# Self attention in a chain of sublayers: head tables on the key and value side, tokens on partitions, unrolled over 16 tiles

**Trace summary.** One profiled execution on the slowest core, in us unless ns is written; L12 is line 12 of the kernel. 1 busy time (PEld: TensorE's weight loads), 2 busy tenths in 40 slices (PEclk: granted clock), 3 DMA queues, 4 the chain that ended last, 5 costly groups with the idle time before them and its releaser, 6 DMA issues. The chain is left out here.

```text
span 3654.3 us, 61676 instructions
## 1 busy us (share of the span) xinstructions
PE 3048.4 (83%) x19143; PEld 2490.4 (68%) x19143; DVE 2081.3 (57%) x4471; ACT 1681.5 (46%) x3850; POOL 1114.5 (30%) x1049
## 2 busy tenths in 40 slices
PE   5999999796269999668888888888758896896998
PEld 3999996686146666457767677677527754775887
DVE  3555552576643333265666656656448846874776
ACT  3666663111012222145656556556447735762332
POOL 2111110000233333243534434343118715760110
PEclk8999997766579999889999999999879997997999
DMA  1111110000046666511111111111000000000000
GB/s 51 32 32 35 32 32 9 10 0 17 20 140 201 196 199 199 181 58 42 57 43 50 49 43 56 43 50 38 30 0 1 1 1 1 1 1 18 26 22 32
DMA packets 112770, 187.21 MB, mean 51 GB/s; under 512 B 19155, under 2 KB 73750, under 8 KB 112038
## 3 DMA queue, kind: packets, MB, share of 16 engines
q1 hardware_dynamic: 93332, 128.95, 11.2%
q0 software_dynamic: 15360, 48.25, 4.7%
q10 hardware_dynamic: 3986, 8.83, 0.6%
HBM read 147.21 MB, written 38.70 MB: 51 GB/s over the span
## 5 line engine op out<-in xcount | busy, mean ns | idle before, releaser
L2535 POOL TENSOR_TENSOR mamba_scan_inp<-mamba_dtu,mamba_scan_b_all 128x512 f32<-128x512 f32 x256 | 319.9, 1273 | 104.9 <-ACT mamba_scan_b_all L2552 51.1
L2660 DVE TENSOR_TENSOR_SCAN mamba_scan_h<-mamba_scan_dec,mamba_scan_inp 128x512 f32<-128x512 f32 x256 | 298.2, 1207 | 30.4 <-ACT mamba_scan_dec L2559 27.6
L1814 PE MATMUL cross_ps_s<-cross_kv_t,cross_q_keys 128*128 128x290 f32 x1536 | 255.9, 309 | 24.3 <-ACT cross_kv_t L1994 17.7
L711 POOL DMA_INDIRECT chosen_rows<-table,top_slots x192 | 181.7, 946 | 284.6 <-DVE chosen_y L821 243.5
L1814 PEld LDWEIGHTS cross_ps_s<-cross_kv_t,cross_q_keys 128*128 128x128 f32 x1536 | 222.6, 192 | 57.8 <-issue 21.6
L1848 PE MATMUL cross_ps_z<-cross_probs_t,cross_kv 128*128 128x512 f32 x768 | 234.3, 434 | 0.0
L361 PE MATMUL moe_experts_pair<-moe_experts_x,moe_experts_wgu 128*128 128x512 f32 x816 | 199.3, 394 | 15.7 <-POOL moe_experts_wd L337 15.7
L2559 ACT ACTIVATE mamba_scan_dec<-mamba_dt,mamba_decay 128x496 f32<-128x496 f32 x256 | 173.2, 679 | 80.7 <-DVE mamba_scan_h L2660 80.7
L821 DVE TENSOR_SCALAR chosen_y<-chosen_ps_y,chosen_rows 128x256 f32<-128x256 f32 x192 | 81.1, 478 | 208.9 <-PE chosen_ps_y L751 208.9
L1304 POOL TENSOR_TENSOR cross_in_q_own<-cross_Q,cross_in_own 128x512 f32<-128x512 f32 x64 | 67.1, 1049 | 432.0 <-DVE cross_in_q L1499 432.0
L2605 PE MATMUL mamba_scan_ps_y<-ident,mamba_scan_weighed 128*128 128x128 f32 x1536 | 196.6, 279 | 0.0
(11 more groups left out here) (333 smaller groups left out, 7332.5 us busy)
## 6 DMA issues: line engine op xcount, KB each, us to landing
chosen_wgu<-in_L_ffn_up SPq DMA_DIRECT2D x64, 384.0 KB, 3.7
y_rows<-chosen_y SPq DMA_DIRECT2D x64, 384.0 KB, 2.4
cross_in_ctx_t<-in_ctx_t SPq DMA_DIRECT2D x64, 257.0 KB, 2.6
cross_raw<-in_ctx SPq DMA_DIRECT2D x64, 256.0 KB, 2.8
cross_kv_tail<-tail_parts SPq DMA_DIRECT2D x64, 99.0 KB
chosen_wd<-in_L_ffn_down SPq DMA_DIRECT2D x64, 96.0 KB
tail_parts<-cross_latent_parts SPq DMA_DIRECT2D x48, 128.0 KB
moe_experts_wgu<-in_L_ffn_up SPq DMA_DIRECT2D x17, 256.0 KB, 2.6
```

Source lines behind the costliest of these rows:

```text
L711: nc.gpsimd.indirect_dma_start(rows[e % 4][:, r, :], None, table[:, :], bass.IndirectOffsetOnAxis(ap=slots[:, e, r:r + 1], axis=0)).then_i ...
L1814: last = nc.tensor.matmul(ps_s[:, g % 2, 0:COLS], q_keys[a][:, c, s4, g * P:(g + 1) * P], kv_t[s2][b][:, c, :], start=(c == 0 and a + b == 0),
L2535: nc.gpsimd.tensor_tensor(inp[c][:, :], dtu[:, c, q * NQ:(q + 1) * NQ], b_all[s][:, :], ALU.mult).then_inc(fed, 1)
L2660: v.tensor_tensor_scan(h[s][c][:, :], dec[c % 2][:, :], inp[c][:, :], 0.0, ALU.mult, ALU.add).then_inc(scanned, 1)
```

**Timings so far.**

| what | value |
|---|---|
| time, median of 3 runs | 3662.61 us (3660.77 to 3663.02) |
| time of the profiled execution | 3656.07 us |
| its span | 3654.3 us, mean granted TensorE clock 0.897 |
| whole span: TensorE matmul / VectorE / ScalarE busy | 3048.4 / 2081.3 / 1681.5 us |
| the stage: first projection to last add | 671.98 to 889.02 us |
| start of the second mask of a tile to that of the last (14 turns) | 690.73 to 867.66 us |

**Computes.**

```python
x = x + _L0_xattn_ref(_layernorm(x, axis=-1), ctx_1024, ctx_1024, ...)
x = x + _L0_attn_ref(_layernorm(x, axis=-1), L0_attn_W_kqv)          # the stage at hand
x = x + _L0_ffn_ref(_layernorm(x, axis=-1), ...)
...
def _L0_attn_ref(x, W_kqv):            # x: B 64, S 32, E 256; H 16, D 16
    kqv = jnp.einsum('bse,fe->bsf', x, W_kqv)
    k, q, v = jnp.split(kqv, 3, axis=-1)
    ...                                # to heads: B, H, S, D
    score = jnp.einsum('bhqd,bhkd->bhqk', q, k) / scale + bias[None]   # scale 16
    score = jnp.where(causal[None, None], score, -jnp.inf)
    attn = jax.nn.softmax(score, axis=-1)
    out = jnp.einsum('bhqk,bhkd->bhqd', attn, v)
    return out.transpose(0, 2, 1, 3).reshape(B, S, E)
```

**Patch.** The tables move from the queries to the keys and values. A head's rows are kept in a key table of four heads (k_own), the queries are used as they come, and each score matmul takes 64 rows, 32 queries as weights and 128 columns of (four heads, key); scores lie with the token on the partition and (head, key) along the row. Values are projected with the key's head of four on the partitions, and ScalarE copies them into a table (v_own) with one block for each head of four and zeros elsewhere, which GpSimd writes once for five buffers. The product with the turned probabilities then lies by token like X, so one add of 128 x 256 serves a tile. The copy of XT is gone. Loops are unrolled in the program, and the stages of a tile stand three turns apart: in one turn the engines project and score tile j+3, take the exponential of j+2, normalise and turn j, and multiply and add j-1. The values' product shares a PSUM bank with the queries' and is made after ScalarE has copied these. The bias is loaded in four transfers, to a layout by token.

Lines taken out are those of the function above and are left out here:

```diff
--- before.py
+++ after.py
@@ -907,212 +907,219 @@
     HD = D // HEADS
...
+    RUN = 4
+    HALF_ROWS = RUN * HD
+    VB = 5
+    SH = 3
     with Space(nc, "self") as sp:
         w = sp.sb("w", [P, KT, 3 * D])
...
+        bias = sp.sb("bias", [P, HEADS, SEQ])
+        own = sp.sb("own", [P, RUN])
+        q_t = [sp.sb(f"q_t{s}", [P, KT, P]) for s in range(2)]
+        k_own = [sp.sb(f"k_own{s}", [P, KT, BPT, RUN, SEQ]) for s in range(2)]
+        v_own = [sp.sb(f"v_own{s}", [P, BPT, GROUPS, RUN, HD]) for s in range(VB)]
+        soft = sp.sb("soft", [P, HEADS, SEQ])
+        shifted = [sp.sb(f"shifted{s}", [P, HEADS, SEQ]) for s in range(SH)]
+        probs = [sp.sb(f"probs{s}", [P, HEADS, SEQ]) for s in range(2)]
+        probs_t = [sp.sb(f"probs_t{s}", [P, GROUPS, P]) for s in range(2)]
+        row = sp.sb("row", [P, 3, HEADS])
+        ps_qv = [sp.ps(f"ps_qv{s}", [P, 2, D]) for s in range(2)]
+        ps_k = [sp.ps(f"ps_k{s}", [P, BANK]) for s in range(2)]
+        ps_s = sp.ps("ps_s", [P, 2, BANK])
         ps_t = sp.ps("ps_t", [P, GROUPS, P])
...
+        ps_o = sp.ps("ps_o", [P, BANK])
+        names = ("loaded", "own_loaded", "bias_loaded", "zeroed", "k_made", "q_made", "v_made", "k_masked", "q_copied", "v_acc", "v_copied", "scored",
+                 "biased", "maxed", "shifts", "exps", "summed", "inverted", "normed", "turned", "t_copied", "attended", "added")
+        S = {n: sp.sem(n) for n in names}
         with sp.block() as block:
             @block.sync
             def _(sync):
...
+                sync.dma_start(w[:, :, :], A["L0_attn_w"]).then_inc(S["loaded"], 16)
+                for r in range(2):
+                    part = slice(r * HALF_ROWS, (r + 1) * HALF_ROWS)
+                    sync.dma_start(own[part, :], A["own16"][part, r * RUN:(r + 1) * RUN]).then_inc(S["own_loaded"], 16)
+                for b in range(BPT):
+                    sync.dma_start(bias[b * SEQ:(b + 1) * SEQ, :, :].rearrange("q (g h) k -> q g h k", h=RUN),
+                                   A["alibi"].rearrange("(h q) g k -> q g h k", q=SEQ)).then_inc(S["bias_loaded"], 16)
             @block.gpsimd
             def _(pool):
...
+                for s in range(VB):
+                    nc.gpsimd.memset(v_own[s][:, :, :, :, :], 0.0).then_inc(S["zeroed"], 1)
             @block.tensor
             def _(pe):
...
+                pe.wait_ge(S["loaded"], 16)
+                def project(t):
+                    cols = slice(t * P, (t + 1) * P)
+                    if t >= 2:
+                        pe.wait_ge(S["k_masked"], KT * (t - 1))
+                    for m in range(KT):
                         for c in range(KT):
...
+                            last = nc.tensor.matmul(ps_k[t % 2][:, m * P:(m + 1) * P], w[:, c, m * P:(m + 1) * P],
+                                                    XT[:, c, cols], start=(c == 0), stop=(c == KT - 1))
+                    last.then_inc(S["k_made"], 1)
+                    if t >= 2:
+                        pe.wait_ge(S["q_copied"], t - 1)
+                        pe.wait_ge(S["v_copied"], t - 1)
+                    for m in range(KT):
+                        for c in range(KT):
+                            last = nc.tensor.matmul(ps_qv[t % 2][:, 0, m * P:(m + 1) * P], w[:, c, D + m * P:D + (m + 1) * P],
+                                                    XT[:, c, cols], start=(c == 0), stop=(c == KT - 1))
+                    last.then_inc(S["q_made"], 1)
+                    pe.wait_ge(S["q_copied"], t + 1)
                     for b in range(BPT):
...
+                        for h in range(RUN):
+                            for c in range(KT):
+                                last = nc.tensor.matmul(
+                                    ps_qv[t % 2][h * SEQ:(h + 1) * SEQ, 1, b * GROUPS * HD:(b + 1) * GROUPS * HD],
+                                    XT[:, c, t * P + b * SEQ:t * P + (b + 1) * SEQ],
+                                    w[:, c, 2 * D:3 * D].rearrange("p (g h d) -> p h g d", g=GROUPS, h=RUN)[:, h, :, :],
+                                    start=(c == 0), stop=(c == KT - 1))
+                    last.then_inc(S["v_made"], 1)
+                def turn(t):
+                    pe.wait_ge(S["normed"], t + 1)
+                    if t >= 1:
+                        pe.wait_ge(S["t_copied"], t)
                     for g in range(GROUPS):
...
+                        last = nc.tensor.transpose(ps_t[:, g, :],
+                                                   probs[t % 2][:, g * RUN:(g + 1) * RUN, :].rearrange("p h k -> p (h k)"), ident[:, :])
+                    last.then_inc(S["turned"], 1)
+                def attend(t):
+                    pe.wait_ge(S["t_copied"], t + 1)
+                    pe.wait_ge(S["v_copied"], t + 1)
+                    if t >= 1:
+                        pe.wait_ge(S["added"], t)
                     for g in range(GROUPS):
                         for b in range(BPT):
...
+                            rows = slice(b * SEQ, (b + 1) * SEQ)
+                            last = nc.tensor.matmul(ps_o[rows, g * RUN * HD:(g + 1) * RUN * HD], probs_t[t % 2][:, g, rows],
+                                                    v_own[t % VB][:, b, g, :, :].rearrange("p h d -> p (h d)"), start=True, stop=True)
+                    last.then_inc(S["attended"], 1)
+                def score(t):
+                    pe.wait_ge(S["k_masked"], KT * (t + 1))
+                    pe.wait_ge(S["q_copied"], t + 1)
+                    if t >= 1:
+                        pe.wait_ge(S["biased"], t)
+                    for c in range(KT):
+                        for b in range(BPT):
+                            for r in range(2):
+                                part = slice(r * HALF_ROWS, (r + 1) * HALF_ROWS)
+                                last = nc.tensor.matmul(
+                                    ps_s[b * SEQ:(b + 1) * SEQ, r, c * P:(c + 1) * P],
+                                    q_t[t % 2][part, c, b * SEQ:(b + 1) * SEQ],
+                                    k_own[t % 2][part, c, b, :, :].rearrange("p h k -> p (h k)"), start=True, stop=True)
+                    last.then_inc(S["scored"], 1)
+                for j in range(-3, TILES + 1):
+                    if j + 3 < TILES:
+                        project(j + 3)
+                    if 0 <= j < TILES:
+                        turn(j)
+                    if 1 <= j:
+                        attend(j - 1)
+                    if j + 3 < TILES:
+                        score(j + 3)
             @block.scalar
             def _(act):
...
+                def exp(t):
+                    act.wait_ge(S["shifts"], t + 1)
+                    nc.scalar.activation(shifted[t % SH][:, :, :], shifted[t % SH][:, :, :], ACT.Exp).then_inc(S["exps"], 1)
+                def take_q(t):
+                    act.wait_ge(S["q_made"], t + 1)
+                    if t >= 2:
+                        act.wait_ge(S["scored"], t - 1)
+                    nc.scalar.copy(q_t[t % 2][:, :, :], ps_qv[t % 2][:, 0, :].rearrange("p (c n) -> p c n", c=KT)).then_inc(S["q_copied"], 1)
                 def take_turned(t):
...
+                    act.wait_ge(S["turned"], t + 1)
+                    if t >= 2:
+                        act.wait_ge(S["attended"], t - 1)
+                    nc.scalar.copy(probs_t[t % 2][:, :, :], ps_t[:, :, :]).then_inc(S["t_copied"], 1)
+                def take_v(t):
+                    act.wait_ge(S["v_made"], t + 1)
+                    if t >= VB:
+                        act.wait_ge(S["attended"], t - VB + 1)
+                    for h in range(RUN):
+                        part = slice(h * SEQ, (h + 1) * SEQ)
+                        nc.scalar.copy(v_own[t % VB][part, :, :, h, :],
+                                       ps_qv[t % 2][part, 1, :].rearrange("p (b g d) -> p b g d", b=BPT, g=GROUPS)
+                                       ).then_inc(S["v_copied" if h == RUN - 1 else "v_acc"], 1)
+                act.wait_ge(S["zeroed"], VB)
+                for j in range(-3, TILES):
+                    if 0 <= j + 2 < TILES:
+                        exp(j + 2)
+                    if j + 3 < TILES:
+                        take_q(j + 3)
+                    if 0 <= j:
+                        take_turned(j)
+                    if j + 3 < TILES:
+                        take_v(j + 3)
             @block.vector
             def _(dve):
...
+                dve.wait_ge(S["own_loaded"], 32)
                 def wide(k):
...
+                    return row[:, k, :].rearrange("p (n o) -> p n o", o=1).to_broadcast([P, HEADS, SEQ])
+                def mask(t):
+                    dve.wait_ge(S["k_made"], t + 1)
+                    if t >= 2:
+                        dve.wait_ge(S["scored"], t - 1)
                     for c in range(KT):
                         nc.vector.tensor_tensor(
...
+                            k_own[t % 2][:, c, :, :, :],
```

(132 more changed lines are left out.)

**Estimate beforehand.** TensorE was taken to bound the stage; a turn falling from 12.6 to 9.8 us saves 2.8 in each of 16, 45 us, with 3 more from the last adds and about 3 lost: 3616 us, range 3582 to 3643.

**Outcome.** The kernel now needs 2.9% less time.

| | before | after |
|---|---|---|
| time, median | 3662.82 us (4 runs, 3660.77 to 3664.58) | 3554.82 us (4 runs, 3551.42 to 3558.30) |
| ratio, 95% interval | | 0.9705 (0.9689 to 0.9722) |
| time of the profiled execution | 3656.07 us | 3552.36 us |
| its span | 3654.3 us | 3550.6 us |
| the stage, first projection to end of last add | 671.98 to 889.02: 217.04 us | 671.65 to 786.34: 114.69 us |

The time falls by 108 us between the medians and by 103.7 us between the profiled executions, and 102.35 us of that lie in the stage. The kernel was forecast at 3616 us, in a range from 3582 to 3643.

A forecast was written before the change was run, and what follows sets the result against it.

The forecast's parts named there:

- That TensorE bounds the kernel before: In the stage before, TensorE is the bound: busy 171.5 of 190 us at clock 0.71, VectorE second at 143.0.
- That VectorE no longer sets the turn: VectorE, with one add for 16 and half its mask, falls to about 5.5 us a tile.
- a turn is the sum of TensorE's work and one wait: In the new stage, TensorE's 9.9 us and a 0.7 us wait give 10.6 at this clock; 9.8 taken.
- the price of a narrow record: On TensorE, 37 to 60 ns a record: scores 1.5 us, values 2.5, probabilities times values 1.2 a turn.
- The second miss: the clock: Query and key projections stay at about 4 us a tile; a higher clock brings the turn from 10.6 to about 9.
- The wait for the query copy: In each turn, the query copy queued behind the exponential adds about 0.7 us of waiting.
- 45 us and 3 saved and about 3 lost: 2.8 us in 16 turns saves 45, last tile's adds 3 more; bias load and pipeline filling cost about that.
- The rival of narrow tiles that don't overlap: Scores and values take 8.2 us each, product 4.1, a turn 25, time near 3860 us; slower given 0.08.

**Why the prediction was wrong in size.**

**The main cause of the outcome.** The stage fell from 217 to 115 us because TensorE's matmuls became short, above all the scores: it was bound by TensorE, whose busy time there fell from 190.2 to 84.0 us, the scores from 85.4 to 10.7. They now use weight tiles of 64 rows and 32 columns, of which several run at a time in the array: 32 records take 0.67 us, against 3.76 us at full clock and 6.66 us at half for the 32 of the kernel before with weights of 128 columns. With the scores alone put back to wide weights, the stage took 62.1 of the 102.35 us more. Part of both numbers is TensorE's clock, which rose from a mean of 0.69 in the stage to 0.92.

**That TensorE bounds the kernel before: right.** With the 16 small adds replaced by one, VectorE did 40 us less work in 160 us and the stage shrank by only 6.2 us, 3.6 of them at the last tile.

**That VectorE no longer sets the turn, so that a turn is the sum of TensorE's work and one wait: wrong in its second half.** Neither engine sets it. A turn of the kernel after is 6.3 us, with TensorE busy for 77% and VectorE for 83%. The turn is a ring of waits: bias, maximum and subtraction on VectorE, exponential and query copy on ScalarE, value projection, transposes, product and scores on TensorE. With the query copy moved ahead of the exponential, the turn fell to 5.84 us. And VectorE's adds, almost free in the kernel before, count now: with 16 of them a tile in the new kernel, the stage took 40.0 us longer.

**The failed step: the price of a narrow record.** The prediction took 37 to 60 ns a record from two other shapes, so 1.5 us for scores, 2.5 for values, 1.2 for the product, 5.2 in all. The chip took 0.67, 1.17 and 0.65, 2.5 in all: 21, 18 and 20 ns a record. The 59 ns came from tiles of half the array with 128 moving columns, of which two fit side by side; a tile of 64 x 32 leaves room for eight. The 37 ns came from tiles of 32 rows and 128 columns of weights, of which four fit, as of the new ones of 128 x 32 with the same 64 moving columns, that took 18 and 20 ns: so the number that fits is not all; the columns of the weights count too, as the table further down shows. That tiles run side by side is seen in the starts of single records, at full clock: eight score records start some 7 ns apart, and the next eight follow 58 to 87 ns behind the last of them; of the wide scores each starts 112 ns behind the last. These three terms are 2.7 us of a forecast turn of 9.8 us that measured 6.3.

The Trainium skill, in "TensorE: Matmul & The Clock Gate", Part 3, Packing small matmuls, says that tiles at different row and column positions run at the same time, 16 of them 10.6 times as fast as one by one; the trace agrees in kind (a full-array record with the same 128 moving columns takes 1.06 us / 8 = 133 ns, a score record 21 ns, 6.3 times less). Part 1 of the same page of the Trainium skill puts the least time from one small matmul's start to the next at about 25 ns; the 64 records of the values started from 716.01 to 716.97 us, every 15 ns. By single records, each with its own weights, the measurement lies below that figure and decides; by the program's matmuls, of two records each, it is 30 ns and above it.

**The second miss: the clock.** The prediction summed the projections at the old clock, 4 us a turn, and took only 0.8 us off its sum of 10.6 for a rise. The clock was 1.00 in the steady part and they took 2.2 us (1.16 and 1.06), 1.8 less. Two neighbouring turns of the kernel before show what the clock cost there; first come stretches at half and at full clock, then the scores of each turn and the first projection of the second:

```profile
769.00:778.00 9.00, 9.00 (x44) 9.00 (x44) 5.17 (x16) 0.63 (x1) 0.00 (x0) 0.50 0.00 0
779.00:785.00 6.00, 5.26 (x68) 4.70 (x66) 5.30 (x16) 1.17 (x3) 0.40 (x1) 1.00 0.00 0
```

```profile
767.90 6.66 PE L985 MATMUL self_ps_s<-self_k_t,self_q_own 128*128 128x32 f32 x32 [0.21 <-DVE self_q_own L1071]
...
781.70 3.76 PE L985 MATMUL self_ps_s<-self_k_t,self_q_own 128*128 128x32 f32 x32
785.30 2.01 PE L971 MATMUL self_ps_q<-self_xt,self_w 128*128 128x128 f32 x8
```

From mask to mask the first turn took 13.98 us (765.31 to 779.29) and the second 10.99, though the clock was at half again from 785.4 to 788.8 us, in its projections. Had all turns been of 10.99 us in place of the mean of 12.64, the stage would have been some 26 us shorter (1.65 times 16, an estimate). By TensorE's busy time it is more: the 256 records of the query and key projections took 62.9 us before and 37.3 after, and scores of 3.76 us in all 16 tiles would have taken 60.2 for 85.4, some 51 us together. So between a quarter and a half of the gain is the clock, an estimate. In this stage of the kernel before the clock fell 16 times, each time while the wide scores ran, 0.2 to 3.7 us into them. A stretch without a gap was not needed: the fall at 768.3 us came 0.4 us into the scores, behind gaps of 0.86 and 0.21 us. Wide scores put into the new kernel brought the clock from 1.00 to between 0.74 and 0.91. So wide scores cost twice, by their own length and by the clock of what follows; what in them brings the clock down was not isolated.

**The wait for the query copy: seen, but too small.** It was taken at 0.7 us and measured 1.38 us, 0.7 the other way. The terms of the forecast add up to 10.6 us for a measured turn of 6.3: 2.7 less for the narrow records, 1.8 less for the projections, 0.7 more for this wait, and the other 0.5 is overlap at the ends of TensorE's groups. Of the 4.3 us the forecast had taken off 0.8. (The forecast's own terms, 45 us and 3 saved and about 3 lost, give 3618 us and not 3616, which is nothing beside the miss.)

**The stages' distance and the size of the parts.** One turn apart in place of three, the stage took 9.2 us more. The parts don't add up, since one hides another: scores 62.1, adds 40.0 and distance 9.2 us make 111 when taken back singly, but 70.3 together, where the adds stand behind the long scores as before. The other 32.1 us are busy time of TensorE, 34.3 us less of it than in the kernel before, with a cheaper product and values and a clock still higher (0.80 for 0.69 in the stage); why the clock stays higher there is open. TensorE's idle time was 29.2 us there and 26.9 before, so the unrolled loops, kept in that kernel, are no large part of the gain. The rival of narrow tiles that don't overlap, at a turn of 25 us, is ruled out by the 21 ns a record.

**What to carry to other kernels.**

Price a matmul on a part of the array by how many such tiles fit in it and by the larger of its weight columns and moving columns, not by the nearest larger shape: 64 x 32 tiles cost 21 ns a record where half-array ones cost 59. When the engine that bounded a stage gets much shorter, look for the ring of waits across engines that is left, and expect work that was hidden before (here 16 small adds a tile, worth 6 us before and 40 after) to count.

**What the hardware showed beside that.**

The starts of single f32 records in the traces, at full clock, come in sets. Within a set they are mostly 6 to 8 ns apart, and the sets follow each other so:

| weights (rows x columns), moving columns | records in a set | from set to set |
|---|---|---|
| 128 x 128, 32 (the scores before) | 1 | 112 ns |
| 128 x 128, 128 (projections) | 1 | 112 ns |
| 128 x 128, 256 (values before) | 1 | 215 ns |
| 128 x 64, 128 (another stage) | 2, evenly spread | 110 ns |
| 64 x 128, 128 (another stage) | 2 | 112 ns |
| 32 x 128, 64 (the product before) | 4 | 112 ns |
| 64 x 32, 128 (the scores after) | 8 | 109 to 133 ns |
| 128 x 32, 64 (the product after) | 4 | 56 ns |

So in these eight shapes a set costs about 112 ns for 128 columns of weights or of moving data, whichever are more, and in proportion. By that an estimate for the new scores, values and product is 14 ns a record, 1.8 us a turn, where 2.5 were measured with the start and end of each group.

Sixteen adds of 32 x 64 took 3.99 us in the kernel before and 2.61 us in the new one, though one of them lasts 220 and 211 ns at the median, so from start to start they came every 0.25 and 0.16 us. In the first each add reads PSUM from another group of 32 partitions than the one ahead of it; in the second four in a row keep to one group. The last tile of the kernel before, outside of its hardware loop, took 3.99 us too, so the loop isn't the reason. The Trainium skill, in "VectorE: DVE Perf Modes", Two Vector instructions with no wait between them, says that an instruction whose input starts in another group of 32 partitions than the last one's is held until all before it have ended. The trace agrees: the starts are 242 to 262 ns apart in the kernel before, where the group changes each time, and in the new one 131 to 155 ns apart within four and 230 to 243 where it changes. It was not tested by itself.

TensorE's clock also fell in the new kernel with 16 adds a tile, where it did less and waited more: it went to half speed from 752 to 755 us, behind 3 us with no matmul (748 to 751). So the clock fell behind a long gap here, and in wide scores in the kernel before.
